# A two-layer cross-attention decoder: one middle chain for each batch, set step by step inside the cross attention of the other batch

## The edit

The units are reordered so that batch 0 does both its head groups first, then batch 1. The middle chain is written once for each batch (64 token rows in place of 128). Each of its steps is placed by a table, `MID_AT`, on a step number, four to a chunk; batch 0's stand in the cross attention 0 of batch 1 and batch 1's in the cross attention 1 of batch 0. Between the two cross attentions lies a gap of 12 chunks' worth of steps that has middle steps, the first maxima and the first scores alone. Keys are made once per batch and third for both head groups (6 blocks in place of 12), and split into high and low by VectorE (batch 0) or GpSimd (batch 1). The context's high and low parts are first added on GpSimd, and the values are one matmul a chunk in place of two. A column tile of the value sum holds two heads (112 columns) and no second matmul for the ones. ScalarE now changes to the Gelu table and back within each cross attention, and two rows of `c_lo` are filled at the start. The picks of cross attention 1 are two matmuls per batch and group.

```diff
-TILES = (((0, 4), (0, 4), (4, BATCH_TILES), (4, BATCH_TILES)), ((0, 4),) * UNITS)
+TILES = (((0, 4), (4, BATCH_TILES)) * B, ((0, 4),) * UNITS)
+TILE_COLS, PAIR_DIMS = 32, 2 * DH1
+GAP = 12
+GAP_AT, LAYER1_AT = 4 * NC * UNITS, 4 * (NC * UNITS + GAP)
+MID_AT = (
+    {"heads0": 66, "heads0_out": 66, "turn0": 73, "turned0": 79, "heads1": 113, "heads1_out": 114, "turn1": 118,
...
+    {"heads0": 160, "heads0_out": 164, "turn0": 167, "turned0": 167, "heads1": 194, "heads1_out": 194, "turn1": 194,
...
+FIRST_MAXIMA_AT = (198, 205, 207, 211, 213, 216)
+FIRST_SHIFT_AT = 223
+FIRST_SCORES_AT = (224, 219, 222)
...
-            last = GH * S
-            for t in range(4):
-                p = pT[(g - 1 + t // 2) % PAIR_DEPTH]
-                w = vals[:, b, c - 1 + t // 2, 2 * e + t % 2, :]
-                pe.matmul(ps[32 * t:32 * t + 32, 6 + u % 2, 0:last], w[:, 0:GH_COLS],
-                          p[:, t % 2 * last:(t % 2 + 1) * last], start=(c == 1), stop=False)
-            for t in range(4):
-                p = pT[(g - 1 + t // 2) % PAIR_DEPTH]
-                w = vals[:, b, c - 1 + t // 2, 2 * e + t % 2, :]
-                mm = pe.matmul(ps[32 * t:32 * t + 32, 6 + u % 2, last:last + S], w[:, GH_COLS:2 * GH_COLS],
-                               p[:, (t % 2 + 1) * last - S:(t % 2 + 1) * last], start=False, stop=(c == NC - 1))
+            for k in (c - 1, c):
+                p = pT[(g - c + k) % PAIR_DEPTH]
+                for t in range(GROUPS):
+                    mm = pe.matmul(ps[TILE_COLS * t:TILE_COLS * (t + 1), 6 + u % 2, 0:QT],
+                                   vals[:, b, k, GROUPS * e + t, :], p[:, t * QT:(t + 1) * QT],
+                                   start=(k == 0), stop=(k == NC - 1))
...
             for g in range(NC * UNITS):
                 u, c = g // NC, g % NC
+                middle_pe(pe, step(layer, g))
...
                 if g >= AHEAD:
                     scores_first_pe(pe, layer, u, c)
+                middle_pe(pe, step(layer, g) + 1)
...
         def keys_pe(pe, i):
-            u, e, b, at = key_block(i)
+            b, at = key_block(i)
...
-            pe.matmul(dst, k_wr[0:C, 0, e, :], c_lo[b][:, at], start=True, stop=False)
-            pe.matmul(dst, k_wr[:, 1, e, :], c_hi[b][0:QKB + 1, at], start=False, stop=False)
-            pe.matmul(dst, k_wr[:, 0, e, :], c_hi[b][0:QKB + 1, at], start=False, stop=True
+            pe.matmul(dst, k_wr[0:C, 0, :], c_lo[b][0:C, at], start=True, stop=False)
+            pe.matmul(dst, k_wr[:, 1, :], c_hi[b][0:QKB + 1, at], start=False, stop=False)
+            pe.matmul(dst, k_wr[:, 0, :], c_hi[b][0:QKB + 1, at], start=False, stop=True
...
+        def context_f_pool(pool, i):
+            pool.tensor_tensor(c_f[b][:, at], c_hi[b][0:ONE + 1, at].bitcast(F32), c_lo[b][:, at].bitcast(F32), ALU.add
...
-                pe.matmul(dst, c_hi[b][0:ONE + 1, keys].bitcast(F32), v_w[:, :], start=True, stop=False)
-                mm = pe.matmul(dst, c_lo[b][:, keys].bitcast(F32), v_w[0:C, :], start=False, stop=True)
+                mm = pe.matmul(ps[0:KP, VALUE_BANKS[i], j * D:(j + 1) * D], c_f[b][:, keys], v_w[:, :],
+                               start=True, stop=True)
...
+        def ff_m_pe(pe, b):
+            for first, bank in ((FB, MID_BANK[b]["gates"]), (0, MID_BANK[b]["values"])):
+                for m in range(FB):
+                    mm = pe.matmul(ps[:, bank, m * SLOT:(m + 1) * SLOT], w1[:, (first + m) * D:(first + m + 1) * D],
+                                   batch(hT, b), start=True, stop=True)
...
+        def middle_pe(pe, at):
+            for b in range(B):
+                when = MID_AT[b]
+                for e in range(2):
+                    if at == when[f"heads{e}"]:
+                        heads_m_pe(pe, b, e)
...
+        def gap_pe(pe):
+            for at in range(GAP_AT, LAYER1_AT):
+                middle_pe(pe, at)
+                for k in range(MAXIMA // 2):
+                    if at == FIRST_MAXIMA_AT[k]:
...
+                        first_maxima_pe(pe, 1, k)
+                if at == FIRST_SHIFT_AT:
+                    shift_pe(pe, 1, 0)
...
             cross_pe(pe, 0)
-            for i in (1, 2):
-                keys_pe(pe, i)
-            values_chunk_pe(pe, 0, (0, 1))
...
+            gap_pe(pe)
             cross_pe(pe, 1)
```

More of the change, by code:

```diff
@@ L306, in ln_dve @@
                               ).then_inc(sem(n + ".norm"), 1)
-            for b, k in meanwhile[1:]:
-                context_dve(dve, b, k)
+            for work in meanwhile[1:]:
+                work(dve)
             if n == "ln0":
@@ L725, in pick_pe @@
+        def pick_pe(pe, e, b):
+            rows_, of = half(b), slice(b, b + 1)
+            pe.wait_ge(*upto("ca1.o", 2 * b + e + 1))
+            for r in range(2):
+                mm = pe.matmul(ps[rows_, PICK_BANKS[e], r * PICK:(r + 1) * PICK],
+                               o_sb[:, 8 * e + r, of, :].rearrange("p b s -> p (b s)"), v_pick[:, r, :],
+                               start=True, stop=True)
+            if b == B - 1:
                 mm.then_inc(sem("ca1.heads"), 1)
@@ new lines, in ff1_act, with heads_m_pe @@
+        def ff1_act(act):
+            for m in range(FB):
+                act.wait_ge(*upto("ff1.h", m + 1))
+                act.activation(gate[:, m, :], ps[:, m, 0:128], ACT.Gelu, bias=v(1, "mlp1_b", m)
+                               ).then_inc(sem("ff1.g"), 1)
+        block = ctx.enter_context(nc.Block())
+        def heads_m_pe(pe, b, e):
+            n, bank = f"m{b}", MID_BANK[b][f"heads{e}"]
+            pe.wait_ge(*upto("ca0.o", 2 * b + e + 1))
+            pe.wait_ge(*upto("ca_wv_in", 16))
+            if b == 0 and e == 1:
+                pe.wait_ge(*upto("m0.aT", 1))
+            for i in range(GH):
+                for j in range(2):
+                    h = 8 * e + GH * j + i
+                    mm = pe.matmul(ps[half(j), bank, i * (DH0 + 1):(i + 1) * (DH0 + 1)], o_sb[0:ONE + 1, h, b, :],
+                                   ca_wv[0:ONE + 1, h, :], start=True, stop=True)
+            mm.then_inc(sem(n + ".heads"), 1)
@@ new lines, in own_residual_pe, with proj_m_pe @@
+        def own_residual_pe(pe, b, biased, bank):
+            pe.wait_ge(*biased)
+            pe.matmul(ps[half(b), bank, 0:D], ident[half(b), half(b)], xb[half(b), :], start=True, stop=False)
+        def proj_m_pe(pe, b, e):
+            n, bank = f"m{b}", MID_BANK[b]["proj"]
+            if e == 0:
+                pe.wait_ge(*upto("ca_wo_in", 16))
+                pe.wait_ge(*upto(n + ".on", 2))
+                own_residual_pe(pe, b, upto("ca0.xb", 1), bank)
+            pe.wait_ge(*upto(n + ".aT", e + 1))
+            for m in range(2):
+                for j in range(2):
+                    mm = pe.matmul(ps[half(b), bank, 0:D], aT[:, 2 * e + m, half(j)], ca_wo[:, GH * e + 2 * j + m, :],
+                                   start=False, stop=(e == 1 and m == 1 and j == 1))
+            if e == 1:
+                mm.then_inc(sem(n + ".proj"), 1)
@@ new lines, in norm_run, with ln_done, rows_done, ln_m_dve @@
+        def norm_run(b, k):
+            return f"{('first', 'second')[b]}{k - 2}"
+        def ln_done(b, k, what):
+            return upto(norm_run(b, k) + ".ln", LN_STEPS.index(what) + 1)
+        def rows_done(b, k, what):
+            return upto(norm_run(b, k) + ".rows", ("rstd", "biased").index(what) + 1)
+        def ln_m_dve(dve, b, k, source, bank):
+            n, own, tokens_ = norm_run(b, k) + ".ln", half(b), ps[half(b), bank, 0:D]
+            dve.wait_ge(*upto(f"m{b}.{source}", 1))
+            dve.bn_stats(stats[own, :], tokens_).then_inc(sem(n), 1)
+            dve.wait_ge(*ln_done(b, k, "stats"))
+            dve.bn_aggr(mv[own, :], stats[own, :]).then_inc(sem(n), 1)
+            dve.wait_ge(*ln_done(b, k, "mean"))
+            dve.tensor_scalar(var[own, :], mv[own, 1:2], EPS, None, ALU.add).then_inc(sem(n), 1)
+            dve.tensor_copy(x[own, :], tokens_).then_inc(sem(n), 1)
@@ new lines, in rstd_m_pool, with biased_m_pool @@
+        def rstd_m_pool(pool, b, k):
+            own = half(b)
+            pool.wait_ge(*ln_done(b, k, "var"))
+            pool.tensor_tensor(rstd[own, :], var[own, :], neg_half[own, :], ALU.pow
+                               ).then_inc(sem(norm_run(b, k) + ".rows"), 1)
+        def biased_m_pool(pool, b, k, row):
+            own = half(b)
+            pool.wait_ge(*ln_done(b, k, "copied"))
+            pool.wait_ge(*rows_done(b, k, "rstd"))
+            pool.tensor_tensor(xb[own, :], x[own, :], rows[own, row, :], ALU.add
+                               ).then_inc(sem(norm_run(b, k) + ".rows"), 1)
+            if b == 1:
+                pool.wait_ge(*rows_done(b, k, "biased"))
@@ new lines, in gelu_set_act, with exp_set_act, gelu_m_act @@
+        def gelu_set_act(act, b):
+            act.wait_ge(*upto("warm", 2 * b + 1))
+            act.activation(warm[:, :], ones[:, :], ACT.Gelu).then_inc(sem("warm"), 1)
```

(163 more changed lines are left out.)

968 lines of the change are left out of this document (456 added, 512 removed), and 26 rows, old and new, of tables (MID_AT, MID_BANK).

## What the kernel has to compute

```python
# layer 0: 16 heads of 64; layer 1: 16 heads of 8; S = 56 tokens, T = 1500 keys, D = 128, ctx has 96 features
h = ln1(x);  x = self_attention0(h) @ wo + bo + x
h = ln2(x);  q = h @ ca_wq;  k, v = ctx @ ca_wk, ctx @ ca_wv
x = softmax(q k^T / 8) v @ ca_wo + bo + x                 # cross attention 0
h = ln3(x);  a, gate = split(h @ ff_w1 + b1);  x = (a * gelu(gate)) @ ff_w2 + b2 + x
h = ln1(x);  q, k, v = split(h @ qkv_w + qkv_b)            # layer 1, causal and masked
x = x + softmax(mask(q k^T * 8 ** -0.5)) v @ proj_w + proj_b
h = ln2(x);  q = h @ q_w + q_b;  k, v = ctx @ k_w + k_b, ctx @ v_w + v_b
x = x + softmax(mask(q k^T * 8 ** -0.5)) v @ out_w + out_b # cross attention 1
h = ln3(x);  x = x + gelu(h @ mlp1_w + b) @ mlp2_w + b
```

## Baseline

| | |
|---|---|
| time, median of 3 runs | 217.47 us |
| the profiled execution's own time | 217.4 us |
| its span, slowest core (all cores 213.9 to 215.6) | 215.6 us |
| TensorE matmul busy | 199.5 us (93%) |
| ScalarE, VectorE, GpSimd busy | 134.3, 117.0, 74.9 us |
| chain that ended last, by engine | PE 81%, DVE 11%, DMA 3%, ACT 2% |
| granted TensorE clock | full in 40 of 40 slices |

### One profiled run, no edit

One profiled execution on the slowest core, in us unless ns is written; L12 is line 12 of the kernel. 1 busy time (PEld: TensorE's weight loads), 2 busy tenths in 40 slices (PEclk: granted clock), 3 DMA queues, 4 the chain that ended last, 5 costly groups with the idle time before them and its releaser, 6 DMA issues.

```text
span 215.6 us, 3864 instructions; the slowest of 8 cores (213.9 to 215.6 us)
## 1 busy us (share of the span) xinstructions
PE 199.5 (93%) x1506; PEld 160.3 (74%) x1506; DVE 117.0 (54%) x216; ACT 134.3 (62%) x260; POOL 74.9 (35%) x83
## 2 busy tenths in 40 slices
PE   0498979899999999999999999999999999999995
PEld 0485967678788788888877975898766667677694
DVE  4038676788676566732232458439675774750031
ACT  6236366497788776687966864767556645546522
POOL 7601066984224423322550862549900000000010
PEclk9999999999999999999999999999999999999999
DMA  4999770000000000000000000000000000000000
GB/s 103 291 306 320 175 282 3 2 5 2 0 3 0 0 0 3 0 0 0 0 5 0 0 0 3 0 0 5 0 0 3 0 3 0 5 0 3 0 3 12
DMA packets 3458, 8.28 MB, mean 38 GB/s; under 512 B 784, under 2 KB 1408, under 8 KB 3440
## 3 DMA queue, kind: packets, MB, share of 16 engines
q1 hardware_dynamic: 3152, 7.95, 11.9%
q10 hardware_dynamic: 288, 0.08, 0.2%
HBM read 7.97 MB, written 0.07 MB: 37 GB/s over the span
## 4 chain that ended last, share of the span: by engine, by line
PE 81%; DVE 11%; DMA 3%; ACT 2%; issue 1%; POOL 0%; ACTq 0%; DVEq 0%; POOLq 0%
PE ps L614 8%; PE ps L518 7%; PE ps L672 5%; PE ps L607 5%; PE ps L604 4%; PE ps L652 4%; PE ps L654 4%; PE ps L605 4%; PE ps L653 4%; DVE pmax L545 3%; DMA cols<-in_cols 3%; PE ps L346 3%; DVE pmax L538 3%; PE ps L1101 2%; PE ps L1100 2%; PE ps L290 2%
## 5 line engine op out<-in xcount | busy, mean ns | idle before, releaser
L624 ACT ACTIVATE pT<-ps 125x448 f32<-125x448 f32 x80 | 42.9, 546 | 26.8 <-PE ps L614 25.1
L545 DVE TENSOR_REDUCE pmax<-ps 112x1 f32<-112x500 f32 (+1 forms) x66 | 43.2, 677 | 21.5 <-PE ps L518 21.5
L632 POOL TENSOR_TENSOR p_lo<-pT,p_hi 125x448 fp32r<-125x448 f32 x20 | 23.8, 1188 | 41.2 <-ACT p_hi L628 41.2
L628 ACT CAST p_hi<-pT 125x448 fp32r<-125x448 f32 x48 | 27.3, 569 | 1.4
L317 POOL TENSOR_TENSOR rstd<-var,neg_half 128x1 f32<-128x1 f32 x6 | 3.3, 557 | 70.6 <-DVE var L299 70.6
L518 PE MATMUL ps<-c_hi,q_hi 99*112 99x500 f32 (+1 forms) x66 | 26.2, 402 | 0.9
L632 DVE TENSOR_TENSOR p_lo<-pT,p_hi 125x448 fp32r<-125x448 f32 x28 | 18.2, 650 | 12.3 <-ACT p_hi L628 11.9
L607 PE MATMUL ps<-qk_hi,k_hl 128*125 128x448 f32 x48 | 19.0, 400 | 0.0
L614 PE MATMUL ps<-q_lo,c_hi 99*125 99x448 f32 x48 | 17.9, 373 | 0.4 <-ACT q_lo L593 0.4
L604 PE MATMUL ps<-q_lo,c_hi 96*125 96x448 f32 x48 | 18.2, 380 | 0.0
L652 PE MATMUL ps<-p_hi,cv_hi 125*97 125x448 f32 x48 | 17.7, 369 | 0.1
(11 more groups left out here) (195 smaller groups left out, 408.9 us busy)
## 6 DMA issues: line engine op xcount, KB each, us to landing
ctxa<-in_ctx SPq DMA_DIRECT2D x2, 594.0 KB, 11.1
full<-in_full SPq DMA_DIRECT2D x1, 631.0 KB, 13.8
sa_wq<-in_sa_wq SPq DMA_DIRECT2D x1, 512.0 KB, 6.7
sa_wk<-in_sa_wk SPq DMA_DIRECT2D x1, 512.0 KB, 7.8
sa_wv<-in_sa_wv SPq DMA_DIRECT2D x1, 512.0 KB, 8.7
sa_wo<-in_sa_wo SPq DMA_DIRECT2D x1, 512.0 KB, 10.0
ca_wq<-in_ca_wq SPq DMA_DIRECT2D x1, 512.0 KB, 13.4
ca_wo<-in_ca_wo SPq DMA_DIRECT2D x1, 512.0 KB, 18.3
```

The lines of the kernel that those rows point to most:

```text
L545: dve.tensor_reduce(pmax[0:w, u % B, t, i % NB:i % NB + 1], ps[0:w, g % 2, 0:BLK], AX.X, ALU.max).then_inc(sem(n + ".free"), 1)
L624: act.activation(pT[g % (DEPTH, PAIR_DEPTH)[layer]][:, :], ps[0:KP, 2 + g % 3, 0:HS], ACT.Exp, scale=scale).then_inc(sem(n + ".p"), 1)
L628: act.copy(p_hi[g % DEPTH][:, :], pT[g % DEPTH][:, :]).then_inc(sem("ca0.ph"), 1)
L632: eng.tensor_tensor(p_lo[g % DEPTH][:, :], pT[g % DEPTH][:, :], p_hi[g % DEPTH][:, :].bitcast(F32), ALU.subtract).then_inc(sem("ca0" + sig ...
```

## Measured

New time over old: 1.0204, so slower.

The changed kernel took 222.88 us (median of 4 runs, 220.39 to 224.35) against 217.76 us before (216.67 to 218.26). The ratio is 1.0204, with a 95% interval of 1.0106 to 1.0301: slower by some 1 to 3%, where 204.5 us was forecast. The execution of 224.35 us, which is also the profiled one, counts as a slow one and is left out of the ratio.

A forecast was written before the change was run, and what follows sets the result against it. TensorE was taken to bound the kernel: about 13 us of work saved, less 1.5 for half-width matmuls and 2 for stalls, plus some 3.5 of idle time, makes 13 us off 217.5, or 204.5 us, range 199 to 211.

The forecast's parts named there:

- fewer idle matmuls: On TensorE: fewer picks and fewer fillers that only keep the clock, together about 1 us saved.
- TensorE bounds the kernel wherever the change acts: Both cross attentions and the middle stage: TensorE busy 67.68 of 67.80, 39.87 of 40.60 and 48.65 of 49.80 us.
- wins little by itself: Middle chain moved into the other batch's cross attention: little gain, its latency being already hidden behind filler; no size given.
- The saving: TensorE work that disappears: keys 4.1 us, values 5.5, value sums 2.4, picks and fillers about 1; together about 13 us.
- The terms against it: Costs set against the 13 us saved: 1.5 us for half-width matmuls and 2 us for new stalls, leaving 9.5 us.
- Half-width work: Feed-forward, projections and transposes: half-width matmuls issued twice, about 1.5 us more.
- new stalls: In-order engines: a Gelu table change, GpSimd context sum or key split can hold a chunk; 2 us allowed beyond slack used.
- The 3.5 us that idle time was to give back: Three stages: TensorE's 2.0 us idle and short hidden waits, filled by two batches' work, give back some 3.5 us.
- The strongest counter-argument: TensorE's queue: some 30 middle steps per batch wait 0.25 us each, 15 us, leaving 219 us; slower by over 1% 0.05.

## Looking back

### Why the prediction was wrong

Between the forecast of 204.5 us and the 222.9 us measured lie 18.4 us. 5.4 us of them are a lost clock; the other 13 are a saving of TensorE work that took place and was all given back.

**The main cause of the measured slowdown is TensorE's clock, which the prediction took up only as a saving: fewer idle matmuls "that only keep the clock".** Four to six cores of every execution were granted half clock for a time, and the slowest core sets the time. It falls behind waits of 0.7, 0.5 and 0.3 us in the gap between the two attentions, where TensorE has only short pieces of the second batch's chain and the first maxima. With fourteen idle matmuls issued ahead of those waits all cores stayed at 0.999 or 1.000 in ten executions, and the time went from 222.9 to 217.4 us, ratio 1.0001 to the kernel before. The change had taken out 2.0 us of idle matmuls, which the forecast booked as a gain. The waits alone do not settle which core falls: the cores that kept the clock have the same ones, and what sets them apart stays open. The Trainium skill, TensorE: Matmul & The Clock Gate, section "What's actually happening", says that the clock is gated by how busy TensorE has lately been and has two levels; the trace agrees, with 1.00 ahead of the fall and 0.50 in the stretches that lie wholly in it.

**"TensorE bounds the kernel wherever the change acts" was false for the stage that was to shrink.** The prediction read 39.87 busy us of 40.60 in the middle stage as a throughput bound. It was a chain whose waits had been stuffed with key and value matmuls until TensorE looked full. Taking 18 key and 24 value matmuls out of the kernel before, some 9 us of TensorE work, moved the time by 0.6 us (1.4 us on a core that kept its clock), and TensorE's waits in the stage went from 0.8 to 6.2 us, 2.8 of them for the norms. So in the old order that work was nearly free and there was almost nothing to win.

**That moving the middle chain into the other batch's cross attention "wins little by itself" had the wrong sign: it costs some 9 us.** With the clock held and the same work put back (every key and value matmul issued twice), the new order took 226.9 us against 217.9 for the kernel before beside it, ratio 1.0411. From the first scores with the shift to the end, which leaves out the changed order of the loads, it is 181.6 us against 173.0, 8.6 us more, although the value sums and the picks keep their saving of 3.5 us in it. In the new order the chain is hidden, and TensorE's throughput is what bounds: there the same 42 matmuls cost 9.3 us of that stretch, their whole duration. The new order pays for each matmul that was once free, and the saving brings it back to 217.4 us. The two cancel.

**The saving was sized well.** Keys, values, value pairs, picks and idle matmuls were forecast at about 13 us and came to 15.0 by the distances between starts (4.3, 5.2, 2.1, 1.4 and 2.0). Only the picks and idle matmuls were off, 3.4 us where about 1 was forecast, and the idle ones are a doubtful gain, since fourteen had to be put into the gap to hold the clock.

**The terms against it were sized badly.** Half-width work was put at 1.5 us and new stalls at 2; together 14.2 us came back. The middle chain, once for each batch, takes 8.3 us more of TensorE, since a float32 matmul with 64 moving columns costs what one with 128 does (8 took 1.71 us, and 8 whole ones 1.79). Splitting three of its groups in the old order, 20 matmuls more, cost 3.25 us by itself. The full price is not paid everywhere: there a half of the projection took 0.17 us, and 0.24 in the changed kernel; why is open. The Trainium skill, the same page, section "Back-to-back issue gap", says that in a stream of weight loads and matmuls the spacing is set by both; the trace fits it, as halving the moving columns left the spacing at 0.11 us an instruction. The attentions' own matmuls took 5.0 us more, from 2.1 us of waits behind them (0.9 on norms, 0.6 on the softmax's exponential, 0.6 on maxima) and, by an estimate of 36 x 0.09 us, 3.2 us from more changes between float32 and fp32r matmuls. The 3.5 us that idle time was to give back never came: TensorE's idle time in the attentions and between them rose from 2.1 to 4.4 us on core 7.

**An edit that the prediction passed over cost about 1 us.** The identity matrix is now loaded second, behind the small `cols`, and TensorE's first transpose, which needs it, moved from 4.8 to 5.2 us to 6.6 to 8.8. The chain of waits of core 7 of the changed kernel begins with that load (before, `cols` stood there with 6.86 us to 8.02):

```profile
1.18 7.05 DMA ident<-in_ident
...
8.27 0.49 PE ps L365
...
9.32 0.58 PE ps L390
```

With the order put back and the clock held the kernel took 216.67 us, ratio 0.995, where with the clock held alone it took 217.43, ratio 1.0001.

**The strongest counter-argument had the right side and the wrong reason.** It had 15 us of waits in TensorE's queue and 219 us in all. The waits that the trace shows in both attentions and the gap, on a core at full clock, are 3.6 us; they mattered by what they did to the clock.

### What to carry to other kernels

A stage in which an engine is 98% busy may still be bound by a chain, if filler was put into its waits: ask what the engine would do if the filler went, and count only the work that the chain itself waits for. Splitting a batch of work in two to overlap the halves can pay the whole price of every small matmul twice; it is worth it only if the waits that it hides were not already used. A new thin stretch on TensorE must be looked at for its clock on every core, since the slowest core sets the time and here waits of half a microsecond were followed by half clock for 7 to 24 us.

### What the runs showed of the hardware that was not expected

- Waits of only 0.3 to 0.7 us with real matmuls between them (TensorE busy 5.2 to 5.7 of 6 us in the profile) came before the clock fell to half. It fell on cores 0, 3, 4 and 6, whose first transposes were at 6.6 to 7.4 us, and not on 1, 2, 5 and 7, at 8.0 to 8.8, which have the same three waits. With the loads put back the fallen cores were not the earliest ones only, so the order of starts alone does not settle which core falls.
- The loss varies. With a mean clock of 0.984 a core of 216.7 us had half clock for 2 x 0.016 x 216.7 = 7 us, with 0.946 one of 222.5 us for 24 us. A mean clock of 0.984 went with 174.6 us from the first scores with the shift to the end (core 6), 0.954 with 179.9 (core 4) and 0.946 with 181.6 (core 3), where cores at full clock took 172.2.
- A change between fp32r and float32 matmuls costs about 0.09 us over the steady 0.20 us spacing.
- Two loads issued 0.45 us apart on one queue are far from equal, whichever comes first: on the eight cores of both kernels the first landed at 2.9 to 3.6 us, and the second at 6.4 to 8.8.
